# A new order of the stages on four engines, and a new assignment of PSUM banks, in a four-layer cross-attention kernel

### What does this kernel compute?

```python
x = L0(x, ctx)                # attention over ctx, sigmoid gate, rms norm
x = L1(x, ctx, token_type, position)
#   x @ qkv for two experts (v, l), chosen by token; rotary; causal attention, 16 heads of 16
#   dense of both experts; residual; cross-attention over ctx, 16 heads of 8; residual
#   silu(x @ gate) * (x @ up) @ down for both experts; residual
for L in (L2, L3):            # two layers of one form
    q = layernorm(x) @ Wq; k, v = split(ctx @ Wkv)      # 16 heads of 64
    x = x + tanh(attn_gate) * (softmax(q k^T / 8 + mask) v) @ Wo
    x = x + tanh(ff_gate) * gelu(layernorm(x) @ W1) @ W2
# x: (32, 64, 256) f32, ctx: (32, 64, 128) f32
```

### What does the change do?

Every engine runs the same instructions as before. The lists of TensorE, ScalarE, VectorE and GpSimd are in a new order, and each product is given another PSUM bank; the list of the sync queue, which issues the transfers, is unchanged. Of the bank table one bank is shown, of the lists the parts that are spoken of below.

```diff
@@ -112,30 +112,30 @@
-    "A0": [("mem", 0, 1), ("ckv", 0, 1), ("shares", 0, 1), ("k1.2", 0, 1), ("kT", 0, 1), ("s0", 0, 1), ("pv0", 0, 1),
-         ("cpv0", 0, 1), ("gu0", 0, 1), ("xT.2", 0, 1), ("s1.2", 0, 1), ("pv1.2", 0, 2), ("w11.2", 0, 1), ("q1.3", 0, 1),
-         ("pv0.3", 0, 2), ("w10.3", 0, 1)],
...
+    "A0": [("k0.2", 1, 1), ("v0.2", 1, 1), ("s0", 1, 1), ("cq", 0, 1), ("ct0", 0, 1), ("cd", 0, 1), ("gu0", 0, 1),
+         ("down", 0, 1), ("q0.2", 1, 1), ("k1.3", 1, 1), ("v0.3", 1, 1), ("v1.3", 0, 1)],
...
@@ -703,154 +703,154 @@
             l0_memory(1)
             l0_scores(0)
             l0_gate_x(0)
+            l0_probs(0)
+            l0_read(0)
+            setup_rope(0)
             l0_scores(1)
-            l0_probs(0)
-            l1_ckv(0)
-            setup_rope(0)
-            l0_read(0)
-            m_k(2, 0, 0)
+            l0_gate(0)
+            m_k(2, 1, 0)
+            setup_shares(0)
             l0_probs(1)
-            setup_shares(0)
-            l0_gate(0)
             l0_read(1)
-            m_k(2, 0, 1)
             l0_gate_x(1)
             l0_gate(1)
-            m_k(2, 1, 0)
+            m_v(2, 1, 1)
             m_k(2, 1, 1)
             l1_xT(0)
-            m_v(2, 1, 0)
-            m_v(2, 1, 1)
+            m_k(2, 0, 0)
             l1_qk(0, 0)
             l1_qk(0, 1)
-            l1_xT(1)
+            l1_ckv(1)
+            m_k(2, 0, 1)
+            l1_ckv(0)
             l1_qT(0, 0)
             l1_v(0)
             l1_qT(0, 1)
-            l1_v(1)
+            l1_xT(1)
+            m_v(2, 0, 0)
             l1_s(0, 0)
             l1_s(0, 1)
+            l1_qk(1, 1)
             l1_qk(1, 0)
-            l1_qk(1, 1)
+            m_v(2, 1, 0)
             l1_pT(0, 0)
-            m_v(2, 0, 0)
...
+            l1_gu(0, 1)
             l1_cpT(1, 1)
-            l1_gu(0, 1)
             l1_cpv(1, 0)
             l1_cpv(1, 1)
+            l1_cd(1)
             l1_gu(0, 2)
-            l1_cd(1)
             l1_down(0, 0)
+            l1_x3T(1)
             l1_down(0, 1)
...
             m_s(2, 1, 0)
+            m_s(2, 1, 1)
             m_pT(2, 0, 0)
-            m_s(2, 1, 1)
+            m_k(3, 0, 0)
+            m_k(3, 1, 1)
             m_pT(2, 0, 1)
             m_pv(2, 0, 0)
...
             m_s(3, 1, 0)
             m_pT(3, 0, 0)
+            m_v(3, 0, 1)
             m_s(3, 1, 1)
+            m_pT(3, 0, 1)
             m_pv(3, 0, 0)
-            m_pT(3, 0, 1)
-            m_pT(3, 1, 0)
             m_pv(3, 0, 1)
             m_wo(3, 0, 0)
...
             m_x2T(3, 1)
+            m_w1(3, 0, 0)
+            m_w1(3, 1, 1)
             m_w1(3, 1, 0)
-            m_w1(3, 1, 1)
             m_w2(3, 0, 0)
...
@@ -1055,162 +1055,162 @@
 
             setup_masks()
             l0_memory(0)
-            l0_memory(1)
             setup_gates()
             l0_exp(0)
             l0_probs(0)
+            l0_memory(1)
+            l0_context(0)
             l0_exp(1)
-            l1_ckv(0)
-            l0_context(0)
+            l0_tanh(0)
             l0_probs(1)
-            m_k(2, 0, 0)
-            l0_tanh(0)
+            l0_squares(0)
             l0_context(1)
-            l0_squares(0)
-            m_k(2, 0, 1)
             l1_squares(0, 0)
             l0_tanh(1)
             l1_rows(0, 0)
-            m_k(2, 1, 0)
             l0_squares(1)
+            m_k(2, 0, 0)
             m_k(2, 1, 1)
-            m_v(2, 1, 0)
             l1_squares(1, 0)
             m_v(2, 1, 1)
             l1_rows(1, 0)
+            l1_ckv(1)
             l1_kT(0)
+            l1_qT(0)
             l1_v(0)
-            l1_qT(0)
-            l1_v(1)
+            l1_ckv(0)
+            m_k(2, 0, 1)
             l1_s(0, 0)
+            m_k(2, 1, 0)
             l1_s(0, 1)
+            m_v(2, 0, 0)
+            m_v(2, 1, 0)
             l1_pT(0, 0)
-            m_v(2, 0, 0)
...
+            l1_cpv(0, 1)
...
             l1_rows(0, 2)
             l1_x3T(0)
+            w_high(2, 4)
             l1_cs(1, 0)
-            w_high(2, 2)
-            w_high(2, 3)
-            w_high(2, 4)
+            w_high(3, 0)
             l1_cs(1, 1)
+            w_high(3, 1)
             w_high(2, 5)
-            w_high(2, 6)
+            w_high(3, 2)
             l1_tanh(0, 0)
             l1_cpT(1, 0)
...
@@ -1475,61 +1475,61 @@
             l0_max(1)
             setup_rope(0)
             l0_normalise(1)
-            setup_media()
-            setup_shares(0)
             l0_fused(0)
             l0_out(0)
+            setup_shares(0)
             l0_fused(1)
+            setup_media()
             l1_xT(0)
+            l0_out(1)
             w_high(1, 0)
-            l0_out(1)
             w_high(1, 1)
+            l1_rope(0, 0)
             w_high(1, 2)
-            l1_rope(0, 0)
+            w_high(1, 3)
             l1_rope(0, 1)
+            l1_spread(0)
             l1_xT(1)
-            l1_spread(0)
-            w_high(1, 3)
             w_high(1, 4)
             w_high(1, 5)
             l1_s(0, 0)
             l1_s(0, 1)
...
@@ -1645,74 +1645,74 @@
             l1_rsqrt(0, 0)
             l0_rsqrt(1)
             w_low(1, 0)
+            w_low(1, 1)
             l1_rsqrt(1, 0)
-            w_low(1, 1)
             w_low(1, 2)
+            w_low(1, 3)
             l1_spread(0)
-            w_low(1, 3)
-            l1_cspread(0, 0)
-            l1_cspread(0, 1)
...
+            w_low(1, 7)
+            w_low(1, 8)
+            l1_cspread(0, 0)
             l1_spread(1)
-            w_low(1, 7)
             l1_rsqrt(0, 1)
+            l1_cspread(0, 1)
...
+            l1_rsqrt(1, 1)
             l1_cspread(1, 1)
-            w_low(1, 10)
+            l1_rsqrt(0, 2)
             w_low(1, 11)
             w_low(1, 12)
-            w_low(1, 13)
-            l1_rsqrt(1, 1)
-            w_low(1, 14)
-            w_low(1, 15)
-            w_low(1, 16)
-            l1_rsqrt(0, 2)
-            w_low(2, 0)
-            w_low(2, 1)
-            w_low(2, 2)
             w_low(2, 3)
             w_low(2, 4)
+            w_low(3, 0)
+            w_low(1, 13)
+            w_low(1, 14)
+            w_low(2, 5)
+            w_low(3, 1)
+            w_low(1, 15)
+            l1_rsqrt(1, 2)
+            w_low(1, 16)
             w_low(1, 17)
...
```

More of the change, by code:

```diff
@@ L729, in _ @@
             l1_qT(0, 1)
-            l1_v(1)
+            l1_xT(1)
+            m_v(2, 0, 0)
             l1_s(0, 0)
             l1_s(0, 1)
+            l1_qk(1, 1)
             l1_qk(1, 0)
-            l1_qk(1, 1)
+            m_v(2, 1, 0)
             l1_pT(0, 0)
-            m_v(2, 0, 0)
+            l1_v(1)
+            l1_pT(0, 1)
             l1_pv(0, 0)
-            l1_pT(0, 1)
             l1_qT(1, 0)
-            m_v(2, 0, 1)
+            l1_pv(0, 1)
+            l1_dense(0, 0)
+            l1_dense(0, 1)
             l1_qT(1, 1)
[L742 to L745, removed]
             l1_s(1, 0)
@@ L749, in _ @@
             l1_cq(0)
+            m_v(2, 0, 1)
+            l1_cs(0, 0)
+            l1_cs(0, 1)
             l1_pT(1, 0)
             l1_pT(1, 1)
-            l1_cs(0, 0)
-            l1_cs(0, 1)
             l1_pv(1, 0)
@@ L756, in _ @@
             l1_dense(1, 0)
+            l1_cpT(0, 0)
             l1_dense(1, 1)
-            l1_cpT(0, 0)
+            l1_cpT(0, 1)
+            l1_cpv(0, 1)
             l1_cpv(0, 0)
-            l1_cpT(0, 1)
+            l1_cd(0)
             l1_x2T(1)
-            l1_cpv(0, 1)
             l1_cq(1)
-            l1_cd(0)
             l1_cs(1, 0)
+            l1_x3T(0)
             l1_cs(1, 1)
-            l1_x3T(0)
             l1_gu(0, 0)
             l1_cpT(1, 0)
+            l1_gu(0, 1)
             l1_cpT(1, 1)
-            l1_gu(0, 1)
             l1_cpv(1, 0)
             l1_cpv(1, 1)
+            l1_cd(1)
             l1_gu(0, 2)
-            l1_cd(1)
             l1_down(0, 0)
+            l1_x3T(1)
             l1_down(0, 1)
-            l1_x3T(1)
             l1_down(0, 2)
@@ L781, in _ @@
             l1_gu(1, 1)
+            m_xT(2, 0)
             l1_gu(1, 2)
-            m_xT(2, 0)
             l1_down(1, 0)
@@ L788, in _ @@
             m_q(2, 0, 1)
+            m_xT(2, 1)
             m_s(2, 0, 0)
-            m_xT(2, 1)
             m_s(2, 0, 1)
@@ L800, in _ @@
             m_pv(2, 0, 1)
+            m_pT(2, 1, 1)
             m_wo(2, 0, 0)
+            m_wo(2, 0, 1)
             m_pv(2, 1, 0)
-            m_pT(2, 1, 1)
-            m_wo(2, 0, 1)
             m_pv(2, 1, 1)
+            m_v(3, 1, 1)
+            m_x2T(2, 0)
             m_wo(2, 1, 0)
-            m_k(3, 0, 0)
-            m_x2T(2, 0)
             m_wo(2, 1, 1)
+            m_k(3, 1, 0)
+            m_w1(2, 0, 0)
             m_k(3, 0, 1)
-            m_w1(2, 0, 0)
+            m_x2T(2, 1)
             m_w1(2, 0, 1)
[L813 to L816, removed]
             m_w1(2, 1, 0)
@@ L821, in _ @@
             m_w2(2, 1, 0)
-            m_v(3, 0, 1)
             m_xT(3, 0)
-            m_v(3, 1, 0)
+            m_v(3, 0, 0)
```

(234 more changed lines are left out.)

### What did one profiled run look like?

One profiled execution on the slowest core, in us unless ns is written; L12 is line 12 of the kernel. 1 busy time (PEld: TensorE's weight loads), 2 busy tenths in 40 slices (PEclk: granted clock), 3 DMA queues, 4 the chain that ended last, 5 costly groups with the idle time before them and its releaser, 6 DMA issues.

```text
span 205.3 us, 4598 instructions; the slowest of 8 cores (203.2 to 205.3 us)
## 1 busy us (share of the span) xinstructions
PE 167.4 (82%) x1780; PEld 128.1 (62%) x1780; DVE 126.0 (61%) x269; ACT 121.8 (59%) x358; POOL 93.1 (45%) x92
## 2 busy tenths in 40 slices
PE   0799996977927856689797999989999799689694
PEld 0678864554305342788396477779986776576693
DVE  0043457798998764777436978847436475847741
ACT  2227696529664566887725027663896779873440
POOL 8900347791999388699757050001105523421100
PEclk9999999999985999699999999999999999999999
DMA  6999999998000062000028500000000000000001
GB/s 118 281 333 317 347 344 338 335 343 278 8 2 0 0 211 99 2 3 0 0 45 271 203 0 3 3 0 3 0 5 0 3 0 0 3 3 0 3 0 51
DMA packets 4196, 20.30 MB, mean 99 GB/s; under 512 B 592, under 2 KB 1488, under 8 KB 2512
## 3 DMA queue, kind: packets, MB, share of 16 engines
q1 hardware_dynamic: 4176, 20.02, 30.0%
HBM read 19.75 MB, written 0.26 MB: 97 GB/s over the span
## 4 chain that ended last, share of the span: by engine, by line
PE 38%; ACT 21%; DVE 19%; POOL 11%; issue 7%; DMA 2%; SPq 0%; ACTq 0%; DVEq 0%; POOLq 0%
PE bank_B L373 9%; PE bank_D L373 8%; PE bank_C L373 8%; ACT e L946 7%; PE bank_A L373 5%; POOL wA L1636 4%; DVE e L1351 3%; ACT vm L862 3%; POOL wB L1636 3%; DMA cst<-in_constants 2%; DVE wA L1410 2%; POOL stats L1600 2%; ACT wA L862 2%; DVE mx L1333 2%; ACT pT L878 1%
## 5 line engine op out<-in xcount | busy, mean ns | idle before, releaser
L1636 POOL TENSOR_TENSOR wA<-wA 128x512 f16<-128x512 f32 x34 | 40.7, 1209 | 34.6 <-ACT wA L862 25.0
L1600 POOL TENSOR_TENSOR stats<-stats,neghalf 128x1 f32<-128x1 f32 x16 | 9.0, 563 | 40.4 <-DVE stats L1226 39.7
L1636 POOL TENSOR_TENSOR wB<-wB 128x512 f16<-128x512 f32 x16 | 19.6, 1250 | 2.9 <-ACT wB L862 2.9
L1410 DVE CAST wA<-wA 128x512 f16<-128x512 f32 x18 | 13.2, 760 | 3.0 <-POOL wA L1636 3.0
L1351 DVE TENSOR_TENSOR e<-e,mx 128x512 f32<-128x512 f32 x16 | 13.1, 817 | 0.5
L1414 DVE TENSOR_SCALAR pT<-x,stats 128x256 f32<-128x256 f32 x8 | 5.0, 620 | 11.7 <-POOL stats L1600 11.7
L862 ACT ACTIVATE wB<-wB 128x512 f16<-128x512 f32 x16 | 9.7, 631 | 2.6 <-POOL wB L1636 2.6
L951 ACT ACTIVATE e<-e 128x512 f32<-128x512 f32 x8 | 5.1, 638 | 10.1 <-DVE e L1338 10.1
L1605 POOL TENSOR_SCALAR stats<-stats 128x1 f32<-128x1 f32 x8 | 2.3, 287 | 19.3 <-ACT pT L878 19.3
L373 PE MATMUL bank_D<-wA,k 128*128 128x512 f16 x36 | 8.6, 379 | 1.4 <-DVE k L1400 1.2
L862 ACT ACTIVATE wA<-wA 128x512 f16<-128x512 f32 x16 | 9.5, 629 | 0.1
(11 more groups left out here) (319 smaller groups left out, 486.9 us busy)
## 6 DMA issues: line engine op xcount, KB each, us to landing
wB<-in_w SPq DMA_DIRECT2D x5, 1024.0 KB, 32.0
wA<-in_w SPq DMA_DIRECT2D x5, 1024.0 KB, 16.8
wA<-in_w SPq DMA_DIRECT2D x2, 1536.0 KB, 10.3
wA<-in_w SPq DMA_DIRECT2D x1, 1792.0 KB, 26.8
wA<-in_w SPq DMA_DIRECT2D x2, 512.0 KB, 9.2
w<-in_w_gate SPq DMA_DIRECT2D x1, 512.0 KB, 6.6
wB<-in_w SPq DMA_DIRECT2D x1, 512.0 KB, 25.2
w<-in_w SPq DMA_DIRECT2D x1, 512.0 KB, 26.0
```

The costliest lines, as they stand in the source:

```text
L1410: nc.vector.tensor_copy(split_parts(n, i)[0], loaded_chunk(n, i)).then_inc(s_high[n], 1)
L1600: nc.gpsimd.tensor_tensor(stats[g][:, 9:10], stats[g][:, 8:9], neghalf[:], ALU.pow).then_inc(sems["r"], 1)
L1636: nc.gpsimd.tensor_tensor(lo, loaded_chunk(n, i), hi, ALU.subtract).then_inc(s_split[n], 1)
```

### How long did it take before?

| | |
|---|---|
| median of 3 runs | 207.32 us (207.03 to 207.59) |
| the profiled execution | 207.1 us, span of its slowest core 205.3 us |
| spans of the 8 cores | 203.2 to 205.3 us |
| busy, share of the span | TensorE 82%, VectorE 61%, ScalarE 59%, GpSimd 45% |
| chain that ended last, by engine | TensorE 38%, ScalarE 21%, VectorE 19%, GpSimd 11% |
| read from HBM | 19.75 MB |

### What was expected?

It took the ScalarE, VectorE and GpSimd chain as the early limit and TensorE as the late one, with any gain in waits. 207.3 - 2.5 (head) - 1 (layer 3) + 0.5 (moved work) gave about 203.5 us, range 199.0 to 208.0.

### Faster or slower?

The kernel now needs 7.0% less time.

The changed kernel takes 192.72 us (median of 4 runs, 192.03 to 194.03) against 207.38 us, a ratio of 0.930 (95% interval 0.926 to 0.935): 14.7 us less. The forecast was 203.5 us, 199.0 to 208.0.

A forecast was written before the change was run, and what follows sets the result against it.

The forecast's parts named there:

- Late, TensorE is the limit: From 140 to 150 us TensorE is busy all 10.00 us, which a new order cannot shorten.
- The head gives 2.5 us: At the kernel's start, fewer key and value copies on ScalarE before group 1's row scaling: 2.5 us net faster.
- The middle is full, and moved work costs 0.5 us there: Moved work comes back among nearly full stages (VectorE busy 9.16 us from 50 to 60 us): about 0.5 us slower.
- Layer 3's softmax gives 1 us: From 170 to 180 us, two weight chunks leave ScalarE's list, a value stage enters, others fill TensorE's gaps: 1 us faster.
- The way to slower: ScalarE stalls twice, for 3 us, on weight chunks of layer 3 that land late: Chunks 0 to 2 ahead of second cross-attention exponentials and first expert tanh: two 3 us stalls, head gain lost, about 211 us.

### Why was the prediction wrong?

**The main cause.** The change took idle time away from TensorE: 34.9 us before and 23.4 after (medians of the 8 cores), 11.5 us of a gain of about 15. The rest is busy time, 166.3 us before and 162.2 after, an estimated half of it because fewer matmuls ran at the lower clock (last section). The idle time went all over the kernel: stages that depend on x stand no longer behind independent work or behind the other group in the lists. Measured by parts: with only the early lists new (up to the first query product of layer 2) the kernel took 198.9 us, with only the late ones 204.1, against 207.4 and 192.7. Two blocks were measured one by one. Cross-attention of group 0 stands ahead of self-attention of group 1: taken back on ScalarE and TensorE in the changed kernel it costs 4.1 us. The rsqrt of layer 2's first norm stood behind two weight chunks on GpSimd: moved ahead of them in the kernel before it gives 2.0 us. The other 8.6 us are not assigned to single blocks, and how much of the gain is TensorE's own order, and how much that of the three engines that feed it, is open.

**Late, TensorE is the limit.** Right for 140 to 150 us, busy all 10.00 us in both kernels. But the late part still gave 3.3 us by itself, from short waits between such stretches.

**The head gives 2.5 us.** This step failed. The forecast counted key and value copies off ScalarE's list ahead of the row scaling of group 1. They did go, but the row scaling ended at 34.51 us (34.05 before), and VectorE began its key spread at 36.05 us (35.65): one of the two key stages that stayed (m_k(2, 0, 0)) now stands late in TensorE's list, so ScalarE idled for its product from 27.28 to 28.73 us and copied keys until 31.15, while group 1's rows had been ready for the sum of squares since 29.05 (before 30.39). Counting the copies ahead of a stage missed when their own inputs come. What was gained up to the end of the first self-attention scores (1.4 us, within the spread of up to 3.5 us that the cores show there) comes behind that point: from the begin of the key spread to the end of these scores it is 4.4 us before and 2.9 after, and the spread itself took 1.23 us in place of 2.87.

**The middle is full, and moved work costs 0.5 us there.** This is the step that put the time out of the range: wrong in sign, and the largest error. VectorE's 9.16 us of 10 between 50 and 60 us were read as a limit; after the change they were 7.88. Between the first scores and the first expert product 5.7 us went, up to the first query product of layer 2 another 3.7, and 2.5 up to that of layer 3. The waits of TensorE before had the clue, 4.0 us on ScalarE's copy of the cross-attention query's input, which stood in the list behind exponentials of the other group, and it wasn't used.

**Layer 3's softmax gives 1 us.** Right in kind: from its first query product to the end 1.6 us went. TensorE's idle time there fell from 6.1 to 4.2 us and its busy time rose by 0.4, as work moved in. How much of it is the softmax was not tried.

**The way to slower: ScalarE stalls twice, for 3 us, on weight chunks of layer 3 that land late.** It didn't come. The first chunk of layer 3's weights was cast on ScalarE from 78.84 to 79.47 us, and the exponentials behind it began at 79.73. The three chunks ahead of the expert layer's first tanh put it at 83.61 us, 1.7 us behind its product, and TensorE had other products.

**The method.** The forecast summed moved instructions, each by the busy time that it takes off one list. Single moves don't sum: group 0's cross-attention first, worth 4.1 us in the new lists, made the old ones 3.2 us slower, by a chain of weight chunks between VectorE and GpSimd ahead of the next residual, and with these chunks moved too the kernel was still 4.5 us slower, as GpSimd fell behind elsewhere.

### What carries over to other kernels?

Where each engine has a fixed list, go through every wait of the critical engine and ask what stood ahead of the late stage in its feeder's list, not what that feeder's busy share is: a stage whose input was there and that ran later is a candidate. It isn't a gain yet: moving ScalarE's copy that TensorE awaited for 4.0 us ahead of the exponentials, and nothing else, made the kernel 1.7 us slower, as the products behind it waited elsewhere. Move such a stage alone only if nothing behind it in the other lists binds next; the one-line move that paid took a tiny instruction out from behind work that waited for a third engine. Look at what a helper does while it waits: GpSimd, made to wait early for two small dependent instructions, stood idle for 10.4 us, and its backlog later held TensorE for 4.6 us.

### What did the runs show of the hardware?

A float32 to float16 cast of 128x512 on VectorE takes 0.41 us, or 1.3 to 2.1 us when it begins beside a running GpSimd instruction of 128x512 or 128x1024 that has a microsecond or more to go, and then ends about 0.3 us behind that one. Beside GpSimd's instructions of 128x1 it stayed at 0.42 us or less. The view of the cast's line, before and after (duration ns: least, median, most):

```profile
L1410 DVE CAST wA<-wA x18: 414/419/2126, 27.8 to 77.1; 128x512 f16<-128x512 f32 x18
```

```profile
L1410 DVE CAST wA<-wA x18: 411/415/1346, 29.0 to 89.9; 128x512 f16<-128x512 f32 x18
```

Five casts were long before, one after: 5.2 us of VectorE's time. VectorE's key spread began at 35.65 us, 0.11 us behind GpSimd's, and took 2.88 us; after the change it began 0.04 us ahead of it and took 1.23, and GpSimd's took 2.95 us in place of 1.91. The Trainium skill ("SBUF — State Buffer", section "Who interferes with whom") says that VectorE and GpSimd share a pair of ports, which VectorE needs for a cast in its fast modes or for two inputs in SBUF, and that the one that issues first holds it for its whole instruction; the traces of these wide instructions agree, 2.09 us against 0.41 for the cast that began at 40.32 us, 0.10 us behind a GpSimd instruction that ended at 42.12.

TensorE's clock fell to 1.2 GHz during its longest wait behind the head: it was busy 0.52 of 5.50 us, and the granted clock of the stretch behind was 0.50 of full speed (before, core 2). The columns are: stretch, its length, busy us (x instructions) of TensorE, its weight loads, VectorE, ScalarE and GpSimd, then the granted clock, the DMA share and GB/s.

```profile
57.00:62.50 5.50, 0.52 (x5) 0.25 (x3) 5.33 (x10) 4.09 (x20) 5.50 (x5) 0.77 0.00 1
```

```profile
60.00:65.00 5.00, 2.37 (x10) 2.03 (x11) 4.93 (x6) 3.05 (x17) 5.00 (x4) 0.50 0.00 0
```

The first expert product, l1_gu(0,0), took 4.47 us before and 2.84 after (medians of the 8 cores), as a second such fall (granted clock 0.88 from 80 to 85 us and 0.77 from 85 to 90) met it; so 1.6 of the 5.7 us gained between the first scores and the end of that product are the clock's, given back where the waits went. In the whole kernel TensorE was busy at 1.2 GHz for 7.7 us before and for 3.2 us after (medians of the 8 cores; on three cores the clock never fell after the change). By the same ratio, 1.6 us for 3.4 us at the lower clock, the clock's part of the whole gain is an estimated 2 us.
